# Graph attention and typed message passing: normalisation groups of 2, 3, 5, 5, 5, 5 tiles, nine self loops moved, and the next block's shifts read later

### What does this kernel compute?

```python
# x: 3125 x 256; 50000 edges (src, dst sorted by dst), 16 edge types
h = (x @ W).reshape(n, 8, 32)                       # self loops are added to the edges
e = leaky_relu(a_src[src] + a_dst[dst], 0.2)
e = exp(e - segment_max(e, dst)[dst])
alpha = e / (segment_sum(e, dst)[dst] + 1e-16)
o = segment_sum(h[src] * alpha, dst) + bias
x = layernorm(x + (gamma * normalised(o) + beta))
# second layer: one 256 x 256 weight per edge type and direction
s = 2 * (x @ loop_weight) + self_bias
fwd = segment_sum((x @ Wf[type])[src] + fb, dst) / in_degree[dst]
bwd = segment_sum((x @ Wb[type])[dst] + bb, src) / out_degree[src]
x = layernorm(x + s + fwd + bwd)
```

### Which lines change?

The normalisation groups become 2, 3, 5, 5, 5, 5 tiles, so there are six instead of five, and ScalarE's roots and the turns of new tiles follow the new cuts. The self loops of tiles 0 to 15 are added ahead of the first group, those of tiles 16 to 24 ahead of the third; their factors are kept in a copy. In the last group of a block, `to_edges` of the next group stands behind the second sum on TensorE instead of ahead of all, the three `z_step` of VectorE stand behind the four columns instead of between them, and TensorE loads tile numbers once per block of 16 instead of per group of four.

```diff
+LATE = 1
+CUTS = (0, 2, 5, 10, 15, 20, 25)
+FIRST = len(CUTS) - 1
+KEPT = 16
...
             def root(k):
                 act.wait_ge(ln_in, k + 1)
-                part = slice(k // 2 % (NT // PART) * PART, ...
+                part = slice(CUTS[k // 2], CUTS[k // 2 + 1]) if k < 2 * FIRST else ...
...
-                if t + 1 < NT // PART:
+                if t + 1 < FIRST:
                     root(2 * (t + 1))
                     root(2 * (t + 1) + 1)
-                if (t + 1) % PART == 0 and t + 1 < NT:
+                if t + 1 in CUTS and t + 1 < NT:
                     keep_turned(t + 1)
...
             def to_edges(g):
-                tiles = loads(pe, mybir.EngineType.PE, tile_of[0][0:1, G * g:G * g + G], NT - 1)
+                if g % G == 0:
+                    tiles[g // G] = loads(pe, mybir.EngineType.PE, tile_of[0][0:1, G * g:G * g + BL], NT - 1)
...
-                if g + 1 < T1 // G:
+                late = q == 3 and b + 1 < NB
+                if g + 1 < T1 // G and not late:
                     to_edges(g + 1)
...
                 for u in range(G):
                     sums(g, u)
+                    if late and u == LATE:
+                        to_edges(g + 1)
...
-                    if u and g + 1 < T1 // G:
+                    if u and g + 1 < T1 // G and not late:
                         z_step(g + 1, u - 1)
                     beside(b, q, u)
...
+                if late:
+                    for k in range(3):
+                        z_step(g + 1, k)
                 if q == 3 and b + 3 < NB:
                     decode_sorted(b + 3, 4)
...
+            v(cp(own[:, :, :], n1[:, :, :]))
+            def add_own(tiles_):
+                for t in tiles_:
+                    lagged(by_head(Hn, Hn, own, t))
+                dve.wait_ge(vs, S.now)
+                for t in tiles_:
+                    lagged(tt(ACC[0][:, t, 0:D], ACC[0][:, t, 0:D], Hn[:, t, 0:D], ALU.add))
+                dve.wait_ge(vs, S.now)
+            add_own(range(KEPT))
...
-            for k in range(NT // PART):
-                part = slice(k * PART, (k + 1) * PART)
+            for k in range(FIRST):
+                part = slice(CUTS[k], CUTS[k + 1])
+                if k == 2:
+                    add_own(range(KEPT, NT))
...
-                dve.sem_inc(xn_ready, PART)
+                dve.sem_inc(xn_ready, part.stop - part.start)
```

More of the change, by code:

```diff
@@ L41 @@
 assert NT % PART == 0
+CUTS = (0, 2, 5, 10, 15, 20, 25)
+assert CUTS[-1] == NT
+FIRST = len(CUTS) - 1
+KEPT = 16
+assert KEPT * (D + 2 * H) >= PAIRS * 512 and CUTS[3] <= KEPT
 ARENA = 9200
@@ L118, in build_program @@
         n0, n1 = (sb(f"n{k}", [NL, NT, H]) for k in range(2))
+        own = M[1]
         stat = sb("stat", [NL, NT, 4])
@@ L504, in root @@
                 act.wait_ge(ln_in, k + 1)
-                part = slice(k // 2 % (NT // PART) * PART, (k // 2 % (NT // PART) + 1) * PART) if k < 2 * (NT // PART) else \
-                    slice((k - 2 * (NT // PART)) * PART, (k - 2 * (NT // PART) + 1) * PART)
+                part = slice(CUTS[k // 2], CUTS[k // 2 + 1]) if k < 2 * FIRST else slice((k - 2 * FIRST) * PART, (k - 2 * FIRST + 1) * PART)
                 act.activation(stat[:, part, 3], stat[:, part, 2], ACT.Sqrt).then_inc(ln_act, 1)
@@ L526, in _ @@
                     if j == 4 and t + 1 < NT:
-                        if (t + 1) % PART:
+                        if t + 1 not in CUTS:
                             keep_turned(t + 1)
                     evict(0, t, j, t == 0)
-                if t + 1 < NT // PART:
+                if t + 1 < FIRST:
                     root(2 * (t + 1))
                     root(2 * (t + 1) + 1)
-                if (t + 1) % PART == 0 and t + 1 < NT:
+                if t + 1 in CUTS and t + 1 < NT:
                     keep_turned(t + 1)
@@ L541, in _ @@
             for k in range(NT // PART):
-                root(2 * (NT // PART) + k)
+                root(2 * FIRST + k)
         @block.tensor
@@ L686, in turn_onehots @@
                 last.then_inc(oht_ps, 1)
+            tiles = {}
             def to_edges(g):
-                tiles = loads(pe, mybir.EngineType.PE, tile_of[0][0:1, G * g:G * g + G], NT - 1)
+                if g % G == 0:
+                    tiles[g // G] = loads(pe, mybir.EngineType.PE, tile_of[0][0:1, G * g:G * g + BL], NT - 1)
                 pe.wait_ge(oht_ready, g + 1)
@@ L695, in to_edges @@
                     to = u * 2 * H
-                    mm(PS[:, 1, to:to + 2 * H], ohT[:, u, :], ADC[g // G % 2][:, ds(tiles[u], 1), :].rearrange("p a k -> p (a k)"),
+                    mm(PS[:, 1, to:to + 2 * H], ohT[:, u, :], ADC[g // G % 2][:, ds(tiles[g // G][G * (g % G) + u], 1), :].rearrange("p a k -> p (a k)"),
                        start=True, stop=True).then_inc(adc_done, 1)
@@ L766, in _ @@
                 for j in range(PAIRS):
-                    if j == 3 and t + 1 < NT and (t + 1) % PART:
+                    if j == 3 and t + 1 < NT and t + 1 not in CUTS:
                         turn_new(t + 1)
                     job(0, t, j)
-                if (t + 1) % PART == 0 and t + 1 < NT:
+                if t + 1 in CUTS and t + 1 < NT:
                     turn_new(t + 1)
@@ L1228, in _ @@
             dve.wait_ge(self_exp, 1)
-            for t in range(NT):
-                lagged(by_head(Hn, Hn, n1, t))
-            dve.wait_ge(vs, S.now)
             dve.wait_ge(acc_taken, T1 + G)
             v(tt(ACC[0][:, :, D:HW], ACC[0][:, :, D:HW], n1[:, :, :], ALU.add))
-            for t in range(NT):
-                lagged(tt(ACC[0][:, t, 0:D], ACC[0][:, t, 0:D], Hn[:, t, 0:D], ALU.add))
-            dve.wait_ge(vs, S.now)
+            v(cp(own[:, :, :], n1[:, :, :]))
[7 more added lines that the diff above has]
+            add_own(range(KEPT))
             def layer_norm(to, of, part, k):
@@ L1257, in layer_norm, with vec @@
                 dve.wait_ge(vs, S.now)
-            def vec(k):
-                return bc[:, k - 2:k - 1, :].broadcast_to([NL, PART, D])
+            def vec(k, part):
+                return bc[:, k - 2:k - 1, :].broadcast_to([NL, part.stop - part.start, D])
             v(ts(n0[:, :, :], ACC[0][:, :, D:HW], 1e-16, ALU.add))
             v(dve.reciprocal(n1[:, :, :], n0[:, :, :]))
-            for k in range(NT // PART):
-                part = slice(k * PART, (k + 1) * PART)
+            for k in range(FIRST):
+                part = slice(CUTS[k], CUTS[k + 1])
+                if k == 2:
+                    add_own(range(KEPT, NT))
                 o = ACC[0][:, part, 0:D]
@@ L1270, in _ @@
                 dve.wait_ge(vs, S.now)
-                v(tt(o, o, vec(2), ALU.add))
+                v(tt(o, o, vec(2, part), ALU.add))
                 layer_norm(ACC[0], ACC[0], part, 2 * k)
-                v(tt(o, o, vec(3), ALU.mult))
-                v(tt(o, o, vec(4), ALU.add))
+                v(tt(o, o, vec(3, part), ALU.mult))
+                v(tt(o, o, vec(4, part), ALU.add))
                 v(tt(o, o, X[:, part, :], ALU.add))
                 layer_norm(X, ACC[0], part, 2 * k + 1)
-                dve.sem_inc(xn_ready, PART)
+                dve.sem_inc(xn_ready, part.stop - part.start)
             v(dve.memset(ACC[0][:, :, 0:Y], 0.0))
@@ L1366, in _ @@
                 dve.wait_ge(vs, S.now)
-                layer_norm(X, X, part, 2 * (NT // PART) + k)
+                layer_norm(X, X, part, 2 * FIRST + k)
                 dve.sem_inc(out_ready, 1)
```

### What does the profiler show before the change?

How to read it: one execution, slowest core, us unless ns; L and a number is a source line. 1 busy time by engine, 2 the same in 40 slices (tenths; PEclk the granted TensorE clock), 3 DMA queues, 4 the chain that set the end, 5 groups by cost and what they waited for, 6 DMA issues and landing times.

```text
span 2741.3 us, 40843 instructions
## 1 busy us (share of the span) xinstructions
PE 2203.8 (80%) x8381; PEld 1236.0 (45%) x8381; DVE 1707.3 (62%) x6436; ACT 725.8 (26%) x2073; POOL 1626.6 (59%) x1658
## 2 busy tenths in 40 slices
PE   5899757777777777737999999999999687777871
PEld 2433345545555555513444445555555343333430
DVE  7599868888888888787200025555545555555557
ACT  0399723333333332112333322222222000000000
POOL 1187064454444454577777437777777677777770
PEclk7899757766666766669999999999999767777665
DMA  1100232222222222314344457766666533333342
GB/s 63 50 1 0 67 89 70 71 75 68 64 70 67 73 69 71 46 37 144 135 147 149 150 164 206 205 202 204 203 205 202 108 104 105 105 104 106 104 102 60
DMA packets 149394, 292.06 MB, mean 107 GB/s; under 512 B 39298, under 2 KB 58100, under 8 KB 149236
## 3 DMA queue, kind: packets, MB, share of 16 engines
q0 software_dynamic: 72448, 165.59, 24.6%
q1 hardware_dynamic: 76788, 124.61, 12.4%
HBM read 178.22 MB, written 111.85 MB: 106 GB/s over the span
## 4 chain that ended last, share of the span: by engine, by line
PE 35%; POOL 7%; DVE 5%; DMA 5%; issue 3%; ACT 0%; DVEq 0%; POOLq 0%; ACTq 0%
PE PS L548 35%; POOL WR L364 7%; DMA WR<-y_table,rows_of 5%; DVE X L816 1%; DVE n L1242 1%; DVE X L813 0%; DVE ACC L813 0%; DVE ACC L1235 0%; ACT ACC L519 0%; DVE ACC L1273 0%; DVE ACC L1274 0%; DVE ACC L1275 0%; DVE ACC L1330 0%; DVE stat L813 0%; PE PS L744 0%
## 5 line engine op out<-in xcount | busy, mean ns | idle before, releaser
L548 PE MATMUL PS<-WR 128*128 128x257 f32 (+3 forms) x2556 | 1007.2, 508 | 193.3 <-DMA WR<-y_table,rows_of 92.0
L364 POOL DMA_INDIRECT WR<-y_table,rows_of x832 | 790.1, 950 | 336.7 <-issue 207.1
L548 PE MATMUL PS<-WR,arena 128*128 128x512 f32 (+1 forms) x2384 | 907.0, 516 | 31.7 <-ACT ACC L519 18.6
L548 PEld LDWEIGHTS PS<-WR 128*128 128x128 f32 (+2 forms) x2556 | 525.8, 234 | 650.7 <-DMA WR<-y_table,rows_of 316.3
L1299 DVE TENSOR_TENSOR ACC<-ACC,PS 128x257 f32 x816 | 346.2, 424 | 449.9 <-PE PS L548 437.1
L368 POOL DMA_INDIRECT order_table<-load,spot x392 | 427.8, 1091 | 240.4 <-issue 124.6
L548 PEld LDWEIGHTS PS<-WR,arena 128*128 128x128 f32 (+1 forms) x2384 | 362.6, 161 | 442.3 <-issue 285.6
L364 POOL DMA_INDIRECT WR<-h_table,idx x208 | 198.4, 954 | 272.8 <-DVE WR L1183 153.2
L364 POOL DMA_INDIRECT arena<-h_table,idx x208 | 198.9, 956 | 200.8 <-DVE WR L1183 150.6
L548 PE MATMUL PS<-ADC,WR 128*128 x832 | 154.0, 322 | 133.2 <-DVE ADC L816 98.4
L813 DVE TENSOR_SCALAR WR<-spots,lo_of 128x128 f32<-128x128 f16 x832 | 257.3, 310 | 0.1
(11 more groups left out here) (207 smaller groups left out, 1747.6 us busy)
## 6 DMA issues: line engine op xcount, KB each, us to landing
y_table<-ACC SPq DMA_DIRECT2D x200, 256.0 KB, 2.0
y_table<-WR SPq DMA_DIRECT2D x200, 256.0 KB, 2.8
WR<-y_table,rows_of POOLq DMA_INDIRECT x832, 3.0
order_table<-load,spot POOLq DMA_INDIRECT x392
WR<-L_gnn_Wf SPq DMA_DIRECT2D x2, 2048.0 KB, 11.1
WR<-L_gnn_Wb SPq DMA_DIRECT2D x2, 2048.0 KB, 12.6
WR<-h_table,idx POOLq DMA_INDIRECT x208, 2.8
arena<-h_table,idx POOLq DMA_INDIRECT x208, 2.8
```

What stands on the lines that cost most here:

```text
L364: pool.indirect_dma_start(out=to, out_offset=None, in_=table, in_offset=bass.IndirectOffsetOnAxis(ap=column, axis=0)).then_inc(done, 16)
L548: return pe.matmul(*args, **kw)
```

### How long did it take before?

| What | us |
|---|---|
| TensorE busy / VectorE busy / GpSimd busy in the span | 2203.8 / 1707.3 / 1626.6 |
| attention, rescale of one block to the rescale of the next (1138.02 to 1169.10) | 31.1 |
| self loops added, 25 tiles (from 1195.00) | 8.48 |
| first normalisation group of five, large operations / all (1205.42 to 1224.77) | 14.8 / 19.4 |
| second group: first square root's reciprocal to the second's (1242.66 to 1252.91) | 10.25 |
| products of 20 tiles from tile 5 on (1324.4 to 1608.6), each | 14.2 |
| GpSimd idle before its first gather of the second layer, waiting for the last store | 59.2 |

### Did it help?

Change in run time: +1.6%.

The changed kernel takes 2785.54 us (median; 2783.28 to 2789.59) against 2743.39 us before, a ratio of 1.0156 with a 95% interval of 1.0139 to 1.0174. The forecast was 2727 us. Both stages that the change touches lose: in the two profiled executions VectorE's last addition of the attention stage starts at 1184.03 us before and 1202.50 us after, 18.5 us later, and TensorE begins the products of tile 5 at 1324.41 us before and 1363.86 us after, 39.4 us later. So about 21 us are lost between these two points. Up to VectorE's last addition the two kernels differ in the attention stage, behind it in the normalisation stage. The 39.4 us at tile 5 are nearly all of the difference between the two spans, 40.5 us (2781.8 - 2741.3).

What follows compares the result with a forecast made beforehand. VectorE was taken to set the attention stage's pace, and everything behind the normalisation to follow TensorE's end. The sum was 2742.7 - 20 (attention) + 3 (normalisation), about 2727 us, range 2704 to 2752.

Steps and rivals of the forecast that it cites:

- TensorE would do ranks and sums while VectorE makes the shifts: Attention stage: with the shifts read behind the second sum, TensorE works during its wait; up to 2 us a block could go.
- The cost of the new waits: Attention, group's end: VectorE waits for TensorE's small products and register loads, then ScalarE's ranks; put at 1.2 us a block.
- the gain: Attention stage: the sums that VectorE waits for come earlier, up to 2 us less per block.
- The net: Attention stage: gain less new waits, 0.8 us less a block over 25 blocks, 20 us less.
- ScalarE's order of roots and evictions: Normalisation: ScalarE takes square roots in order between its evictions, one pair behind each tile, which makes TensorE idle.
- TensorE's first turn: Normalisation: the first group takes about 10.6 us with two tiles, not 19.4, so TensorE starts 14.5 us earlier.
- ScalarE's roots of the third group hold back the copy of tile 2: Normalisation: tile 2's copy stands behind the roots of the five-tile group 2; 16 us idle behind tile 1.
- The fifth pair of roots: Normalisation: an added pair behind tile 4, with nothing buffered at the boundary, costs 10 us more.
- About 3 us more in this stage: Normalisation: the lead of 14.5 us is spent on waits for roots, leaving the stage about 3 us longer.
- the 4.5 us that TensorE had idled behind tile 1 before: Normalisation: for groups of five, ScalarE's roots between evictions already cost TensorE 4.5 us of idling a tile.
- The strongest way to a slower kernel: Attention: steps at the group's end cost VectorE 2.5 us a block and free less than 2; with the stalls, 2758 us.

### Why was the prediction wrong?

**The outcome.** A gain of 16 us was forecast and a loss of 42 us measured (2743.39 to 2785.54 us), outside the range given. The loss has two causes of nearly equal weight, one in each half of the change. In the attention stage the products of the next block's shifts, moved behind the second sum, come late, while TensorE's wait that they were to make use of stays. In the normalisation stage waits in the program order of SyncE and ScalarE hold TensorE for 32.2 us more than before, against a start that is 14.0 us earlier. Each half was run by itself: with the attention half alone the kernel took 2761.64 us, and with the normalisation half alone 2758.67 us, against 2741.32 us before.

**The main cause in the attention stage: the products of the next block's shifts stand behind the second sum on TensorE.** With TensorE's old order put back and the z steps left together at the group's end, the kernel took 2728.54 us against 2747.69 us before. By the ratios to the kernel before, 1.0067 with the late products and 0.9938 without, they cost about 35 us (27 to 44 us by the two intervals). The step that failed was that TensorE would do ranks and sums while VectorE makes the shifts, so that up to 2 us a block could go. In the trace TensorE takes its products in the order of its program. It does the one-hots and counts early, then meets the ordering product, which needs what VectorE makes behind the shifts, so it stands still for 5.5 us a block, before about 4.9 us (98.8 us in 18 waits; before, 66.5 us in 13 waits and the other blocks' 4.5 to 4.8 us without a named releaser). The sums could not fill the wait either, as VectorE weighs their columns behind the shifts too: the last three blocks with late products have no ordering product, and there TensorE idled 6.42, 6.64 and 5.15 us until the first sum. The shifts' own products, which before came first and needed no weighing, are then late. ScalarE waits for them with the two one-hot copies behind (101.9 us in 20 waits in the changed kernel; before, the same copy waited 18.8 us in 8 times, for the transposes), and VectorE waits 1.0 us a block at the first z step. The wait was not filled, and the work moved behind it came late.

**The cost of the new waits** was put at 1.2 us a block. At the first z step 20.8 us in 21 waits were measured, and the waits for ranks rose from 8.1 to 14.2 us in the same 640 us: together 1.3 us a block, so this term was well sized. But it was put down to the three steps standing together, and these, with the products in their old place, were part of a gain; the wait at the z step went with the late products. What was mis-sized is the gain: VectorE's waits for sums fell from 43.3 to 22.9 us, 1.0 us a block, and the wait behind the rescale of the accumulators rose from 11.8 to 18.7 us. The net was +0.5 us a block, not -0.8 us.

**A term that the sum lacked: TensorE's clock in the last block.** The last block took 20.8 us in the profiled execution, before 14.9 us, about 6 us more, although nothing in its code is late. Its granted clock was 0.53 of full speed from 1181 to 1202 us, before 0.89 from 1163 to 1184 us: TensorE was almost always at the lower of its two levels, 1.2 GHz, where it had mostly been at 2.4 GHz, and eight small products took 1.73 instead of 1.06 us. In three kernels with the late products the clock was 0.53 to 0.59 and the last block took 20.0 to 20.8 us; in a fourth it was 0.76 and the block took 16.6 us; in four without them it was 0.89 to 0.97 and the block took 14.4 to 14.9 us. Each kernel was profiled once. The four with late products run the same attention instructions, so the code ahead does not fix this clock alone, and the 6 us are those of one execution. The Trainium skill, page "TensorE: Matmul & The Clock Gate", section "Part 1: The HAM clock gate (the "warmup" mystery)", lists two states of the engine, 1.2 and 2.4 GHz. The trace agrees in direction: the same eight products take 1.73 us where the granted clock is 0.53, and 1.06 us where it is 0.89. In all eight traces the clock is lower with the late products, but why it stays low through the last block no run here isolates.

**The cause in the normalisation stage: the stores of tile 0 stand in SyncE's queue behind the backward weights, and these behind five normalised tiles.** The step that failed here is that the prediction followed ScalarE's order of roots and evictions, and put the wait for the stores in SyncE's queue at nothing. SyncE issues these weights once five tiles are normalised, and the stores of products behind them. The first group no longer holds five tiles, so the weights were issued at 1256.80 instead of 1224.84 us, the first store went out at 1265.10 us, and ScalarE waited 17.4 us for a free slot with TensorE idle for 19.7 us behind it. With SyncE waiting for two tiles instead of five the whole change took 2773.37 us against 2741.32 us, a ratio of 1.0103 instead of 1.0156 and so about 12 to 14 us less loss, and that idle time fell to 2.1 us. The Trainium skill, page "DMA: Bandwidth & Descriptors", section "Queues, rings and completion order", says that descriptors of one row are taken in the order of the ring on each DMA engine. The trace agrees: the slot became free 7.7 us after the first store's issue, where such stores land in 2.0 us at the median.

**The steps that held.** TensorE's first turn came 14.0 us earlier in its wait, forecast 14.5 us. That ScalarE's roots of the third group hold back the copy of tile 2 was forecast as 16 us of idling; once the weights no longer hid it, 16.2 us were measured. The fifth pair of roots was forecast at 10 us and cost 11.2 us. With the copy of the turned tile put ahead of the roots as well, the kernel took 2761.52 us against 2747.69 us, a ratio of 1.0054: the loss of this half is gone. From TensorE's last sum to tile 10 that kernel's trace has 207.5 us against 211.4 us before, so smaller first groups gain about 4 us in this trace, when the queues of SyncE and ScalarE follow the new cuts; the kernel times don't show a gain, as 1.0054 and the 1.0067 of the attention half alone lie within each other's intervals.

**The sum of the normalisation stage.** "About 3 us more in this stage" was 17 us for this half alone: the idle times of TensorE between its first turn and tile 5 rose from 19.9 to 52.1 us in the changed kernel, its products there took 2.7 us longer at a lower granted clock (0.80, before 0.90), and only 14.0 us of lead stood against them. Nor do the prediction's own terms make 3: 16 + 10 - 4 - 14.5 is 7.5 us, and it takes the 4.5 us that TensorE had idled behind tile 1 before, which the text doesn't take off, to come to 3. And 2742.7 - 20 + 3 is 2725.7, not 2727. Neither slip bears on the outcome.

**The strongest way to a slower kernel** was told as z steps that cost 2.5 us a block, with 2758 us. Their place was not the fault: with them standing together and TensorE's old order kept, the kernel gained about 17 us by its ratio of 0.9938 (2728.54 against 2747.69 us).

### What carries over to other kernels?

When a group is made smaller so that the next stage starts sooner, list every wait with the old group size in it, on every engine and on the DMA-issuing queue above all, and ask what stands behind that wait in program order; here a wait for five tiles held back the stores of the first two. When an instruction is moved later in an engine's program to fill a wait, look up what the next instruction waits for: if it waits for the same producer, directly or because the producer's work stands behind the same step, the idle time stays and the moved work is late. Change the two sides of such a move one at a time, since one of them may be the gain: here VectorE's side gained about 17 us, and TensorE's side cost about 35 us.

### What did the runs show that was not expected?

Three small VectorE steps of 0.18 us, spread between a group's sums before, did better standing together at the end of a block's last group: 2728.54 us against 2747.69 us, in a kernel that also loads its tile numbers once a block, which alone brought nothing (2741.42 us against 2741.32 us). In the trace the last group of a block becomes 0.5 us longer (6.95 against 6.48 us) and the three others together 1.1 us shorter (24.09 against 25.18 us), most of it in the second group (6.93 against 7.84 us). That the z steps make the second group shorter, two groups later, no run here isolates.

The last block's time went with its clock: the same instructions took 14.4 to 14.9 us where the granted clock was 0.89 to 0.97, 16.6 us where it was 0.76, and 20.0 to 20.8 us where it was 0.53 to 0.59.
